# Hop 2 of a graph network: 12 of 52 edge rounds from a stored float32 weight matrix

## The chip, the cores and the metric

The kernel runs on one core of one Trainium2 chip. The metric is the device time of one launch in microseconds (us). The core has TensorE (PE in the rows, with PEld for its weight loads), VectorE (DVE), ScalarE (ACT), GpSimd (POOL) and SyncE (SP, which only issues DMAs here). Times below come from the profiler; a line number such as L594 is a line of the kernel before.

## The reference

Two layers of graph network, attention and experts work on 3,125 nodes of 256 features. What matters here is the first graph part: two hops of a normalised adjacency with 53,125 weighted edges, sorted by destination.

```python
deg  = segment_sum(w, dst)                    # w: edge weights
dinv = where(deg > 0, rsqrt(max(deg, 1e-12)), 0)
norm = dinv[src] * w * dinv[dst]
h = x
for _ in range(K_HOPS):                       # 2 hops, ALPHA = 0.5
    msg = segment_sum(norm[:, None] * h[src], dst)
    h = (1.0 - ALPHA) * msg + ALPHA * x
h = relu(h) @ W.T + b
```

A later layer sums `h[src]` over the same edges without weights.

## The kernel before

The edges are cut into 416 tiles of 128 edges, eight tiles to a round, 52 rounds to a hop. Node rows lie in 25 tiles of 128 rows; `AT` in SBUF holds the transposed sums, 2 x 128 features by nodes.

**A round.** GpSimd fetches the 128 source rows of a tile with one indirect DMA of 128 KB (`gather_pass`, L509). VectorE writes a one-hot matrix of 128 edges by 80 destinations, scaled by the edge weight (`one_hots`, L727). TensorE multiplies the one-hot by the rows, eight tiles into one PSUM bank (L594). ScalarE copies the round's sums out (`sums_out`, L1330), TensorE turns them in slot 4 of the next round (`turn`, L566) and VectorE adds them to a window of `AT` (`window_sum`, L740). The fetched rows have 16 places, two rounds. This wait sets the pace between GpSimd and TensorE:

```python
for k in range(U):
    if r >= RING[h]:
        pool.wait_ge(product_done[h], r * U + k + 1)
    gather(src_i[:, r * U + k:r * U + k + 1], r % RING[h], k)
```

**The count matrix.** Beside both hops the kernel builds a dense bfloat16 matrix of edge counts for the later layer, in 8 slabs of 26 pieces (a piece, or sub, is two tiles of edges, 20 destinations wide). Per sub VectorE writes two cell matrices of 128x500 (`cells_of`, L1755), ScalarE two source one-hots with two instructions each (`sources_of`, L1321 and L1323), TensorE multiplies them (`build_tile`, L938), and VectorE adds the 128x500 result to the slab in SBUF (`add_cells`, L1765). SyncE stores each full slab of 2,550 KB to DRAM (L228) before VectorE clears it for the next (L1776). Slabs 0 to 3 are built beside hop 1, slabs 4 to 7 beside hop 2. `subs_of(h, r)` says which subs a round builds: three a round in nine of twelve rounds.

**Other work beside the hops.** Beside hop 1 TensorE multiplies keys and values (L902, L912), which ScalarE copies out (L1342, L1343) and VectorE normalises (L1618 to L1625). Beside hop 2 it makes one attention product per node tile (L991), which VectorE adds (L1817).

**Between and behind the hops.** After hop 1 VectorE closes the sums (`close_hop`, L1667), TensorE turns them into rows (L984), ScalarE scales them into `N` (L1353), and SyncE writes them to the DRAM table that hop 2's gathers read. After hop 2 `close_hop` runs again.

**What orders the work.** Every engine's program is written out by hand; engines wait on semaphores. Within a round TensorE has slots k = 0 to 7, one per tile, and a dictionary by (r, k) says what else it does in a slot (`with_build`). VectorE's round in `add_pass` is: one-hots of the next round, the sums of the first sub and the cells of the third (`mid`), `window_sum` of the round before, then `build_round` and the rest.

Of the kernel before, what the change touches and what calls it, by code (L numbers as in the profile page):

```python
# [33 lines left out]
P = 128  # L34
# [6 lines left out]
U = 8  # L41
# [24 lines left out]
RING = {1: 2, 2: 2, 3: 2, 4: 2}  # L66
# [15 lines left out]


class Bank:
# [5 lines left out]
    def next(self):  # L90
        need = self.n + 1 - (len(self.banks) if self.writer else 0)
        if need > 0:
            self.eng.wait_ge(self.wait_on, need)
        bank = self.banks[self.n % len(self.banks)]
        self.n += 1
        return bank

# [19 lines left out]
def build(nc, a, out):  # L117
    with ExitStack() as ctx:
# [50 lines left out]
        adjacency = nc.dram_tensor("adjacency", (SLABS, P, T, SLABW), BF16, kind="Internal").ap()  # L169
        table = [nc.dram_tensor(f"table{i}", (NP, HID if i == 3 else D), F32, kind="Internal").ap()  # L170
# [7 lines left out]
        edges_loaded, dst_loaded = sem("edges_loaded"), sem("dst_loaded")  # L178
        wa_loaded = [sem("wa0_loaded"), sem("wa1_loaded")]
# [4 lines left out]
        idx_ready = [sem(f"idx_ready{h}") for h in range(4)]  # L184
        gathered = [[sem(f"gathered{h}_{k}") for k in range(RING[h + 1] * U // 2 if h < 2 else 2)] for h in range(4)]
        onehot_ready = [sem(f"onehot_ready{h}") for h in range(5)]
        product_done = [sem(f"product_done{h}") for h in range(5)]
        added = [sem(f"added{h}") for h in range(5)]
        pass_ready = [sem(f"pass_ready{h}") for h in range(5)]
# [13 lines left out]
        bias_loaded = sem("bias_loaded")  # L203
# [13 lines left out]
        sums_copied, sums_turned = sem("sums_copied"), sem("sums_turned")  # L217
        sums_cleared, scales_ready = sem("sums_cleared"), sem("scales_ready")
# [31 lines left out]
        iota500 = WB[:, 2310:2560].bitcast(F16)  # L250
        sums = WB[0:DEGW, 0:512].rearrange("p (b d) -> p b d", d=D)
# [114 lines left out]
        bdT = A2[:, 5120:5632].rearrange("p (j d) -> p j d", d=P)  # L366


        QUADS = -(-T // 4)
        TABLE_DMAS = [GROUPS, GROUPS, GROUPS]  # L370
# [21 lines left out]
        def _(sp):  # L392
# [3 lines left out]
            load(sp, AS[0:ROUNDS, 0:U * P].bitcast(I32), a["dst_rounds"], dst_loaded)  # L396
# [3 lines left out]
            load(sp, WA[:, 0:2048], a["wkvT"], wa_loaded[0])  # L400
            load(sp, WA[:, 2048:3072], a["wq"], wa_loaded[0])
            load(sp, WA[:, 3072:4096], a["woT"], wa_loaded[0])
            load(sp, WA[:, 4096:4608], a["wgT"], wa_loaded[0])
            load(sp, bias_b[:, :], a["L0_gnn_b"].partition_broadcast(P), bias_loaded)
            load(sp, mixb_b, a["L0_mix_b_out"].partition_broadcast(P), bias_loaded)
            load(sp, cols[:, 0:75], a["cols"], cols_loaded)
            for dst, src in ((wout1, "L1_mix_w_out"), (memk, "memk"), (memv, "memv"),
                             (WB[:, 2048:2304], "rw1"), (rw2, "L1_ffn_router_w2"), (b3, "L1_ffn_expert_b3")):
                load(sp, dst, a[src], wb_loaded)
            for dst, src in ((gout_b, "L1_mix_g_out"), (bout_b, "L1_mix_b_out"), (b2b_b, "L1_gnn_b2b")):  # L410
                load(sp, dst, a[src].partition_broadcast(P), wb_loaded)
# [1830 lines left out]
```

## Time and profile before

| what | value |
|---|---|
| median of 3 runs | 2937.07 us (2936.42 to 2938.73) |
| the profiled execution's own time | 2936.82 us |
| its span, first to last instruction | 2935.0 us |
| TensorE busy | 2452.3 us (84%) |
| VectorE / ScalarE / GpSimd busy | 1173.2 us (40%) / 798.3 us (27%) / 881.2 us (30%) |
| hop 1, first to last gather issue | 102.62 to 637.31 us |
| hop 2, first to last gather issue | 668.74 to 1188.52 us |

Busy shares of the whole span mix stages with different limits, so the two hops are read by themselves: which engine issues without pause there, and which ones wait for it.

### The profile page before, as it was taken

Reading aid. Unit: us, or ns where it says so; the run is one execution under the profiler, and the core shown is the slowest. Engines: PE = TensorE matmul, PEld = TensorE weight load, DVE = VectorE, ACT = ScalarE, POOL = GpSimd, SP = SyncE. Lnnn points to the kernel's source line nnn. Section 1 sums busy time; section 2 is a strip of 40 time slices with the busy share of each in tenths; the row PEclk is TensorE's granted clock in tenths of the full one; section 3 lists DMA queues with packets and bytes.
Section 4 is the critical chain, followed back from the end, with each engine's and each line's share of the span. In section 5 each row is a group of like instructions: output and inputs, shape, how many; then the busy total and the mean of one; then the engine's idle time right before and its main releaser. Section 6 shows DMA issues by size and latency. Waiting matters only on the chain.

```text
span 2935.0 us, 31427 instructions
## 1 busy us (share of the span) xinstructions
PE 2452.3 (84%) x10808; PEld 1507.9 (51%) x10808; DVE 1173.2 (40%) x3101; ACT 798.3 (27%) x1924; POOL 881.2 (30%) x919
## 2 busy tenths in 40 slices
PE   4587777765676666689979998999999998999999
PEld 3344444433333333467735564555555556566665
DVE  8686666746465554532672313150000004121221
ACT  0563453523242432133231104320000021423222
POOL 1477777756777777120030000120000000000000
PEclk9899999978888987679989999999999999989999
DMA  3334434343434444010022210032111000000001
GB/s 101 98 98 139 140 104 140 106 135 113 141 105 142 126 120 140 25 56 1 29 75 80 84 58 29 33 108 65 50 50 51 29 1 22 1 11 11 11 11 44
DMA packets 77692, 211.73 MB, mean 72 GB/s; under 512 B 16493, under 2 KB 33893, under 8 KB 76121
## 3 DMA queue, kind: packets, MB, share of 16 engines
q0 software_dynamic: 40800, 111.47, 13.0%
q1 hardware_dynamic: 36729, 98.17, 10.2%
q8 instruction: 93, 1.52, 0.2%
q14 instruction: 70, 0.57, 0.1%
HBM read 169.10 MB, written 40.47 MB: 71 GB/s over the span
## 4 chain that ended last, share of the span: by engine, by line
PE 64%; DMA 13%; DVE 8%; POOL 6%; issue 6%; ACT 2%; DVEq 1%; ACTq 0%; POOLq 0%
PE ps L1174 16%; PE ps L1210 14%; DMA rows<-table,src_i 13%; PE ps L1146 7%; PE ps L594 7%; POOL rows L509 6%; PE ps L1268 5%; PE ps L1039 3%; PE ps L1050 3%; PE ps L1230 1%; PE ps L875 1%; PE ps L1068 1%; PE ps L938 1%; PE ps L1005 1%; DVE onehot L727 1%
## 5 line engine op out<-in xcount | busy, mean ns | idle before, releaser
L509 POOL DMA_INDIRECT rows<-table,src_i x832 | 803.5, 966 | 360.5 <-issue 263.6
L594 PE MATMUL ps<-rows,onehot 128*80 128x256 f32 x1664 | 533.0, 427 | 311.0 <-DMA rows<-table,src_i 246.5
L594 PEld LDWEIGHTS ps<-rows,onehot 128*80 128x80 f32 x1664 | 247.4, 166 | 562.8 <-issue 399.4
L1174 PE MATMUL ps<-AS,WA 128*128 128x400 f32 (+1 forms) x768 | 259.5, 501 | 11.8 <-ACT NN L1446 5.1
L1446 ACT ACTIVATE AS<-ps,small 128x400 f32<-128x400 f32 (+1 forms) x224 | 131.2, 586 | 334.3 <-PE ps L1174 334.3
L727 DVE TENSOR_SCALAR onehot<-iota_w,rel,wgt 128x80 f32<-128x80 f32 x848 | 212.2, 342 | 11.0 <-PE ps L594 7.6
L1174 PE MATMUL ps<-NN,WA 128*128 128x400 f32 (+1 forms) x640 | 213.5, 495 | 1.0 <-ACT rows L1459 0.7
L1174 PEld LDWEIGHTS ps<-AS,WA 128*128 128x128 f32 x768 | 148.7, 194 | 121.5 <-issue 5.8
L1765 DVE TENSOR_TENSOR NN<-NN,ps 128x500 f32 x208 | 140.5, 675 | 168.8 <-PE ps L938 154.9
L1321 ACT ACTIVATE NN<-WB,AS 128x128 bf16<-128x128 f16 x416 | 163.2, 392 | 104.5 <-PE ps L938 103.8
L2180 DVE SCALAR_TENSOR_TENSOR X<-ps,WA,X 128x256 f32<-128x256 f32 x150 | 72.6, 484 | 272.1 <-PE ps L1268 272.1
L938 PE MATMUL ps<-NN 128*128 128x500 bf16 x416 | 165.4, 398 | 14.8 <-DVE NN L1765 7.5
L1323 ACT ACTIVATE NN<-NN,ones 128x128 bf16<-128x128 bf16 x416 | 167.0, 402 | 13.4
L1174 PEld LDWEIGHTS ps<-NN,WA 128*128 128x128 f32 x640 | 122.4, 192 | 88.9 <-issue 1.5
L1446 ACT ACTIVATE NN<-ps,small 128x400 f32<-128x400 f32 (+1 forms) x64 | 37.3, 585 | 476.3 <-PE ps L1174 476.3
L2124 DVE SCALAR_TENSOR_TENSOR AS<-ps,small,AS 128x408 f32 x32 | 20.3, 643 | 347.3 <-PE ps L1210 346.5
L1210 PE MATMUL ps<-WA,NN 128*128 128x408 bf16 x768 | 137.1, 336 | 0.0
L1210 PE MATMUL ps<-onehot,NN 128*128 128x408 bf16 x768 | 136.1, 336 | 0.0
L1268 PE MATMUL ps<-WA,AS 128*128 128x256 f32 x600 | 135.5, 388 | 0.0
L1755 DVE TENSOR_SCALAR NN<-WB,AS 128x500 bf16<-128x500 f16 x416 | 130.5, 369 | 0.3
L740 DVE TENSOR_TENSOR AS<-AS,ps 128x160 f32 x104 | 33.2, 320 | 228.5 <-PE ps L566 210.4
L1268 PEld LDWEIGHTS ps<-WA,AS 128*128 128x128 f32 x600 | 104.1, 192 | 31.4 <-issue 13.0
(362 smaller groups left out, 3162.3 us busy)
## 6 DMA issues: line engine op xcount, KB each, us to landing
adjacency<-NN SPq DMA_DIRECT2D x8, 2550.0 KB, 9.3
onehot<-adjacency SPq DMA_DIRECT2D x40, 510.0 KB, 3.6
WA<-adjacency SPq DMA_DIRECT2D x40, 510.0 KB, 3.6
rows<-table,src_i POOLq DMA_INDIRECT x832, 2.7
table<-NN SPq DMA_DIRECT2D x10, 640.0 KB, 3.3
table<-WA SPq DMA_DIRECT2D x25, 256.0 KB, 2.0
WA<-in_experts SPq DMA_DIRECT2D x6, 768.0 KB, 4.3
table<-AS SPq DMA_DIRECT2D x5, 640.0 KB, 6.0
```

Source lines behind the costliest of these rows:

```text
L509: nc.gpsimd.indirect_dma_start(slot_of(h, j, k), None, table[h - 1][:, :], bass.IndirectOffsetOnAxis(index, 0)).then_inc(gathered[h - 1][( ...
L594: nc.tensor.matmul(EDGE[j][0:DEGW, 0:D], onehot[:, j * U + k, 0:DEGW], slot_of(h, j, k), start=(k == 0), stop=(k == U - 1)).then_inc(produ ...
L727: nc.vector.tensor_scalar(onehot[:, buffer * U + k, 0:width], iota_w[:, 0:width], rel[:, bass.ds(c, 1)], wgt[:, bass.ds(c, 1)], ALU.is_equ ...
L938: nc.tensor.matmul(build_bank(s)[:, 0:CELLS], sources_in[:, n % CELL_RING, :], cells[:, n % CELL_RING, :], start=(j == 0), stop=(j == 1)). ...
L1146: mm = nc.tensor.matmul(slab_banks(b)[c][:, 0:SLABW], rows16, pieces[i % 4][:, n, :], start=(t == 0 and part == 0), stop=(t == T - 1 and p ...
L1174: mm = nc.tensor.matmul(o[:, 0:n.stop - n.start], weights[:, k, c * P:(c + 1) * P], src[:, k, n], start=(k == 0), stop=(k == chunks - 1))
L1210: mm = nc.tensor.matmul(banks[c][:, 0:SLABW], hidden16(t)[:, part, f], pieces[i % 4][:, n, :], start=(t == 0 and part == 0), stop=(t == T ...
L1268: mm = nc.tensor.matmul(o[:, 0:D], h2[:, k, t * P:(t + 1) * P], w[:, 2, k, :], start=(k == 0), stop=(k == KC - 1))
L1321: nc.scalar.activation(hot, iota500[:, 0:P], ACT.Abs, scale=-1.0, bias=source_in[:, n:n + 1]).then_inc(source_step, 1)
L1323: nc.scalar.activation(hot, hot, ACT.Relu, scale=-1.0, bias=ones[:, 0:1]).then_inc(sources_ready, 1)
L1446: nc.scalar.activation(dst[:, c, n], o[:, 0:n.stop - n.start], ACT.Relu, bias=bias[:, c:c + 1]).then_inc(pa_free, 1)
L1765: nc.vector.tensor_tensor(part, part, build_bank(s)[:, 0:CELLS].rearrange("p (t n) -> p t n", n=SUBW), ALU.add).then_inc(slab_added, 1)
```

## The change

In hop 2, the edge rounds 0, 2, ..., 22 (12 of 52, `DENSE_ROWS`) are no longer gathered. Their edges come from a float32 weight matrix: for each of their 48 subs ("weighted" subs) hop 1 builds, beside the count matrix, a 128x500 block of edge weights and stores it in DRAM.

- **Hop 1** takes the subs in another order (`build_order`, weighted and unweighted ones mixed), in 10 rounds a slab (`SLAB_ROUNDS`). For each tile of a weighted sub VectorE makes one more matrix (source one-hot times the leading bfloat16 part of the weight), ScalarE two more (the two other parts), and TensorE three more 128x500 products into bank `TA[2]`; ScalarE copies the finished block out and SyncE stores it (256,000 bytes, 48 times).
- **Hop 2** has 40 gathered rounds. Beside them TensorE multiplies the hop's rows, kept in SBUF (`hop_rows`), by the stored blocks: 4 groups of 12 subs, each 25 node tiles by 2 halves, 128x240 float32, 50 products a group (`weighted_product`), six or seven a round. SyncE brings the blocks back in 20 loads of 614,400 bytes in runs of 400 bytes, three buffers. When a group is done, VectorE adds its 12 subs to `AT` one after the other (`take_weighted`, in rounds 10, 19, 28 and 37). The slabs of the count matrix start at rounds 1, 11, 21, 31 and take 8 rounds each.
- The rows after hop 1 go to places beside `N`, in six table stores. Nine weight loads for later layers move from the start to behind hop 2. If an edge round doesn't fit the dense form, a general pass does hop 2 (`GENERAL2`); it has no turns with these inputs.

```diff
+DENSE_GROUPS, GROUP_ROUNDS = 4, 3
+DENSE = DENSE_GROUPS * GROUP_ROUNDS
+DENSE_ROWS = [2 * i for i in range(DENSE)]
+SPARSE_ROWS = [r for r in range(ROUNDS) if r not in DENSE_ROWS]
...
+        SLAB_STARTS = {1: [2, 14, 27, 39], 2: [1, 11, 21, 31]}
+        SLAB_ROUNDS = {1: [3, 2, 3, 2, 3, 3, 2, 3, 2, 3], 2: [3, 3, 4, 3, 3, 3, 4, 3]}
...
+        STEPS_PER_ROUND = [7, 6, 6, 6, 6, 6, 6, 7]
+        GROUP_PERIOD, FIRST_DENSE = 9, 2
...
+        TAKE_ROUNDS = {FIRST_DENSE + g * GROUP_PERIOD + len(STEPS_PER_ROUND): g for g in range(DENSE_GROUPS)}
...
# gather_pass
-            for r in range(ROUNDS):
+            for r, row in enumerate(fast_rows(h)):
...
-                    gather(src_i[:, r * U + k:r * U + k + 1], r % RING[h], k)
+                    gather(src_i[:, row * U + k:row * U + k + 1], r % RING[h], k)
...
# build_tile, TensorE
+                    if weighted(s):
+                        pe.wait_ge(weights_copied, weights_before(s))
...
+                if weighted(s):
+                    for part in range(3):
+                        mm = nc.tensor.matmul(TA[2][:, 0:CELLS], weighted_in[:, (2 * weights_before(s) + j) % CELL_RING, part, :],
+                                              cells[:, n % CELL_RING, :], start=(j == 0 and part == 0), stop=(j == 1 and part == 2))
+                mm.then_inc(built, 1)
...
# sources_of, ScalarE
+                        if weighted(s):
+                            act.wait_ge(sources_ready, made_by(s, j, 2) - 2)
...
+                            for part in (1, 2):
+                                nc.scalar.activation(weighted_in[:, m % CELL_RING, part, :], hot, ACT.Identity,
+                                                     scale=part_w[:, of_tile, part:part + 1]).then_inc(sources_ready, 1)
...
+                    act.wait_ge(built, 2 * subs[i] + 2)
+                    if done >= W_STAGED:
+                        act.wait_ge(weights_stored[done % W_STAGED], 16 * (done // W_STAGED))
+                    nc.scalar.copy(weights_out[:, done % W_STAGED, :], TA[2][:, 0:CELLS]).then_inc(weights_copied, 1)
...
# cells_of, VectorE
+                    if weighted(s):
+                        of_tile = 2 * WEIGHT_SUBS.index(ORDER[s]) + j
+                        nc.vector.tensor_scalar(weighted_in[:, (2 * weights_before(s) + j) % CELL_RING, 0, :], iota500[:, 0:P],
+                                                source_in[:, tile:tile + 1], part_w[:, of_tile, 0:1], ALU.is_equal, ALU.mult).then_inc(cells_ready, 1)
...
# weighted_product, TensorE
+                mm = nc.tensor.matmul(TA[2][:, c * GROUPW:(c + 1) * GROUPW].rearrange("p (s n) -> p s n", n=SUBW),
+                                      hop_rows(t)[:, c * P:(c + 1) * P], cols, start=(step == 0), stop=(t == T - 1),
+                                      skip_group_check=True)
...
# take_weighted, VectorE
+                    at = dve.value_load(weight_base[0:1, n:n + 1], min_val=0, max_val=WIDE - SUBW)
...
+                    if n:
+                        dve.wait_ge(weighted_added, n)
...
+                    nc.vector.scalar_tensor_tensor(out=win, in0=new, scalar=dense_ok, in1=win,
+                                                   op0=ALU.mult, op1=ALU.add).then_inc(weighted_added, 1)
...
# sync
+            while loads or slabs:
+                if loads and (not slabs or loads[0][0] < slabs[0][0]):
+                    load_weights(loads.pop(0)[1])
+                else:
+                    store_slab(SLABS // 2 + slabs.pop(0)[1])
```

How the change moves instructions, at the three places that the prediction speaks of; the rows are the programs' own order, and their line numbers are those of the program they come from.

GpSimd, the gather pass of hop 2. Before, L509 is the gathers, with a register load ahead and the branch of a pass that has no turns here behind:

```order
L506 TENSOR_LOAD degree_passes_i
L506 ISA x2
L509 DMA rows<-table,src_i 128x256 x416
L519 COMPARE_AND_BRANCH
L520 UNCONDITIONAL_BRANCH
```

Now, with L636 the gathers and L674 the register load of the general pass:

```order
L648 UNCONDITIONAL_BRANCH
L636 DMA rows<-table,src_i 128x256 x320
L674 TENSOR_LOAD general_i
L674 ISA x2
L675 COMPARE_AND_BRANCH
```

The pass is 96 gathers shorter; that of hop 1 keeps its 416.

TensorE, round 2 of hop 1, the first with builds. Before: L594 is a tile of edges, L938 a build, L902 keys and values, L566 the turn.

```order
L594 MATMUL ps<-rows,onehot 80x256
L938 MATMUL ps<-NN 128x500
L594 MATMUL ps<-rows,onehot 80x256
L566 MATMUL ps<-ident,WB 128x80 x2
L938 MATMUL ps<-NN 128x500
L594 MATMUL ps<-rows,onehot 80x256
L902 MATMUL ps<-WA,NN 128x512
L938 MATMUL ps<-NN 128x500
```

The same stretch now: L728 is the tile of edges, L1092 the build, L1096 its three weight products, L1054 keys and values, L698 the turn.

```order
L1092 MATMUL ps<-NN 128x500
L1096 MATMUL ps<-NN,WB 128x500 x3
L728 MATMUL ps<-rows,onehot 80x256
L698 MATMUL ps<-ident,WB 128x80 x2
L1092 MATMUL ps<-NN 128x500
L728 MATMUL ps<-rows,onehot 80x256
L1054 MATMUL ps<-WA,NN 128x512
L1092 MATMUL ps<-NN 128x500
L728 MATMUL ps<-rows,onehot 80x256
L1092 MATMUL ps<-NN 128x500
L1096 MATMUL ps<-NN,WB 128x500 x3
```

Each tile of a weighted sub has three products behind its build; here the first and the third sub of the round are weighted.

VectorE, late in hop 2, between the cells of the next round's first two subs and its slab sums. Before: L1755 cells, L727 the one-hots of a round, L1760 and L1765 a sub's register load, wait and sum.

```order
L1765 TENSOR_TENSOR NN<-NN,ps 128x25x20
L1755 TENSOR_SCALAR NN<-WB,AS 128x500 x4
L727 TENSOR_SCALAR onehot<-iota_w,rel,wgt 128x80 x8
L1760 TENSOR_LOAD late_offset
L1760 ISA x2
L1765 ISA
```

Now, in gathered round 37: L1980 cells, then `take_weighted` (L2052 register load, L2060 wait and sum; four rows, twelve times over), of which the second fence has the last sum, and then L865, the one-hots of round 39, and L1990 and L1995, a sub's load, wait and sum.

```order
L1980 TENSOR_SCALAR NN<-WB,AS 128x500 x4
L2052 TENSOR_LOAD WB
L2052 ISA x2
L2060 ISA
L2060 SCALAR_TENSOR_TENSOR AS<-ps,small,AS 128x2x20
```

```order
L2060 SCALAR_TENSOR_TENSOR AS<-ps,small,AS 128x2x20
L865 TENSOR_SCALAR onehot<-iota_w,rel,wgt 128x80 x8
L1990 TENSOR_LOAD late_offset
L1990 ISA x2
L1995 ISA
L1995 TENSOR_TENSOR NN<-NN,ps 128x25x20
L1980 TENSOR_SCALAR NN<-WB,AS 128x500 x2
```

All twelve sums stand between the cells of round 38's first two subs and the one-hots of round 39.

## Rows read from the trace of the kernel before

**Rows 1.** Timeline of GpSimd, hop 2: start us, length us, engine, line, instruction [idle before]

```profile
668.74 0.94 POOL L509 DMA_INDIRECT rows<-table,src_i  x1 [30.49 <-issue]
...
1188.52 0.95 POOL L509 DMA_INDIRECT rows<-table,src_i  x1 [0.30 <-PE ps L594]
```

**Rows 2.** Waits of GpSimd, whole span: total us, times, longest us

```profile
POOL rows L509 <- PE ps L594: 96.9, 318, 0.3
```

**Rows 3.** Busy time by stretch (us, instructions), then granted clock, DMA share, GB/s

```profile
668.70:1189.50 520.80, 340.88 (x1258) 189.19 (x1259) 274.55 (x819) 171.19 (x473) 394.31 (x416) 0.85 0.41 125
102.60:638.30 535.70, 397.00 (x1568) 219.89 (x1567) 345.66 (x969) 228.15 (x610) 409.22 (x416) 0.93 0.40 122
```

**Rows 4.** The same view, 78 us of hop 1 without a slab store

```profile
270.00:348.00 78.00, 61.86 (x250) 33.28 (x250) 55.74 (x161) 42.03 (x115) 59.11 (x63) 0.98 0.36 105
```

**Rows 5.** Waits of TensorE in hop 1, 142 to 262 us

```profile
PE ps L594 <- DMA rows<-table,src_i: 20.5, 19, 5.9
```

**Rows 6.** Waits of TensorE in hop 2, 800 to 920 us

```profile
PE ps L594 <- DMA rows<-table,src_i: 34.6, 30, 6.6
PE ps L594 <- DVE onehot L727: 6.0, 4, 1.6
```

**Rows 7.** Timeline of TensorE in hop 1 (first two) and hop 2

```profile
293.49 0.38 PE L938 MATMUL ps<-NN 128*128 128x500 bf16 x1
293.70 0.60 PE L594 MATMUL ps<-rows,onehot 128*80 128x256 f32 x2
...
798.02 1.03 PE L991 MATMUL ps<-WA,NN 128*128 128x256 f32 x4
798.89 0.59 PE L594 MATMUL ps<-rows,onehot 128*80 128x256 f32 x2
```

**Rows 8.** Groups by line and shape, 142 to 622 us: busy, mean ns | idle before

```profile
L1323 ACT ACTIVATE NN<-NN,ones 128x128 bf16<-128x128 bf16 x204 | 81.9, 402 | 6.6
L1342 ACT COPY AS<-ps 128x512 f32<-128x512 f32 x48 | 28.1, 585 | 169.6 <-PE ps L902 169.6
```

**Rows 9.** Timeline of VectorE in hop 1

```profile
155.52 1.47 DVE L1672 TENSOR_TENSOR X<-X,bias_b 128x1280 f32<-128x1280 f32 x1
...
162.18 1.25 DVE L1755 TENSOR_SCALAR NN<-WB,AS 128x500 bf16<-128x500 f16 x4
```

**Rows 10.** Timeline of GpSimd, the gathers issued beside them

```profile
155.79 2.02 POOL L509 DMA_INDIRECT rows<-table,src_i  x1 [0.31 <-issue]
...
163.10 0.94 POOL L509 DMA_INDIRECT rows<-table,src_i  x1 [0.30 <-issue]
```

**Rows 11.** DMA issues: instruction, count, KB each, median us to landing

```profile
adjacency<-NN SPq DMA_DIRECT2D x8, 2550.0 KB, 9.3
...
rows<-table,src_i POOLq DMA_INDIRECT x832, 2.7
table<-NN SPq DMA_DIRECT2D x10, 640.0 KB, 3.3
```

**Rows 12.** Chain of waits, a gather that lands during a slab store (start us, us)

```profile
782.66 9.16 DMA rows<-table,src_i
```

**Rows 13.** Timeline of VectorE in hop 2: sums with register loads between

```profile
817.05 1.95 DVE L727 TENSOR_SCALAR onehot<-iota_w,rel,wgt 128x80 f32<-128x80 f32 x8
...
821.03 0.32 DVE L740 TENSOR_TENSOR AS<-AS,ps 128x160 f32 x1
821.85 0.68 DVE L1765 TENSOR_TENSOR NN<-NN,ps 128x500 f32 x1 [0.50 <-PE ps L938]
823.03 0.68 DVE L1765 TENSOR_TENSOR NN<-NN,ps 128x500 f32 x1 [0.50 <-DVE NN L1765]
```

**Rows 14.** Timeline of VectorE at hop 2's end: the last window sum, `close_hop`

```profile
1195.85 0.32 DVE L740 TENSOR_TENSOR AS<-AS,ps 128x160 f32 x1 [4.58 <-PE ps L566]
1197.15 1.49 DVE L1667 TENSOR_TENSOR AS<-AS,VB 128x1280 f32<-128x1280 f32 x1 [0.63 <-DVE base_i L762]
```

More of the change, by code:

```diff
@@ L81, with build_order, weights_before @@
 assert SLABS * SLAB_SUBS == SUBS
+DENSE_GROUPS, GROUP_ROUNDS = 4, 3
+DENSE = DENSE_GROUPS * GROUP_ROUNDS
+DENSE_ROWS = [2 * i for i in range(DENSE)]
+SPARSE_ROWS = [r for r in range(ROUNDS) if r not in DENSE_ROWS]
+SPARSE = len(SPARSE_ROWS)
+GROUP_SUBS = 4 * GROUP_ROUNDS
+WEIGHT_SUBS = [4 * r + q for r in DENSE_ROWS for q in range(4)]
+WEIGHTS = len(WEIGHT_SUBS)
+GROUPW = GROUP_SUBS * SUBW
+W_STAGED, W_PIECES = 2, 3
+GENERAL2 = 5
+def build_order():
+    order = []
+    for b in range(SLABS):
+        subs = range(b * SLAB_SUBS, (b + 1) * SLAB_SUBS)
+        with_weights = [s for s in subs if s in WEIGHT_SUBS]
+        counted = [s for s in subs if s not in WEIGHT_SUBS]
+        done = 0
+        for i in range(SLAB_SUBS):
+            if done * SLAB_SUBS < i * len(with_weights) + len(with_weights) // 2 and done < len(with_weights):
+                order.append(with_weights[done])
+                done += 1
+            else:
+                order.append(counted[i - done])
+    return order
+ORDER = build_order()
+assert sorted(ORDER) == list(range(SUBS))
+def weights_before(q):
+    return len([s for s in ORDER[:q] if s in WEIGHT_SUBS])
 class Bank:
@@ L96, in next, with use @@
         return bank
+    def use(self, banks):
+        if self.writer:
+            self.eng.wait_ge(self.wait_on, self.n)
+        self.banks = banks
 class Steps:
@@ L598, in product_pass @@
                     side.get((r, k), lambda: None)()
-            turn(ROUNDS - 1)
+            turn(rounds - 1)
+            if h == 2:
+                return
             with pe.If(windows > 1):
@@ L946, in both @@
                             side[r, k]()
[L947 to L948 removed]
+                        subs = subs_of(h, r)
+                        for i, q in enumerate(subs):
+                            if 0 <= last_slot(h, r, i) - k <= 1:
+                                build_tile(h, q, 1 - (last_slot(h, r, i) - k))
                     return both
@@ L1571, in degrees @@
                 dve.sem_inc(degree_ready, 1)
+                by_row = wparts[:, 0:2 * U * DENSE, :].rearrange("p (r n) s -> p r n s", n=2 * U)
+                for part in range(3):
+                    st.add(nc.vector.tensor_copy(part_w[:, :, part].rearrange("p (r n) -> p r n", n=U), by_row[:, :, 0:U, part]))
+                st.settle()
             shift = sc[:, 200:200 + T]
```

296 lines of the change are left out of this document (216 added, 80 removed).

## Prediction, written before the change was run

> **What bounds the kernel now.** I read four views of the two hops. First the timeline of GpSimd: in hop 2 the first gather is issued at 668.74 us and the last at 1188.52 [rows 1], 415 steps in 519.78 us, so 1.2525 us a gather and 10.02 us a round of eight. Then its waits: it stood 318 times behind a TensorE product, never longer than 0.3 us [rows 2], which is also the idle time ahead of a gather that waited for nothing [rows 10]. So GpSimd issues without a pause, and the hop lasts as long as its 416 gathers. The third view confirms it from the other side: TensorE waits 20.5 us in 120 us of hop 1 and 34.6 us in 120 us of hop 2 for gathered rows [rows 5, 6]. The fourth, busy time by stretch, gives what is left elsewhere: in hop 2 TensorE is busy 341 of 521 us, VectorE 275, ScalarE 171; in hop 1 397, 346 and 228 of 536 [rows 3].
>
> How far may another engine fall behind before GpSimd notices? There are 16 places for gathered rows, 16 x 1.25 = 20 us; a gather needs 1.25 us to issue and 2.7 us to land [rows 11]. That leaves TensorE about 16 us. A gather that lands after 9.16 us beside a slab store [rows 12] fits in, and indeed never stopped GpSimd.
>
> **The change, part by part.** The sum is made against the profiled execution: span 2935.0 us, own time 2936.8, which is 0.3 us under the median.
>
> *Gathers removed.* 96 of hop 2's 416 gathers go: 96 x 1.2525 = **-120.2 us**, if GpSimd stays the one that sets the pace.
>
> *Hop 1, TensorE.* Each weighted sub adds 6 products of 128x500. One starts 0.21 us ahead of its follower when they run back to back [rows 7], so 48 x 6 x 0.21 = 60 us, 17.6 us of it in slab 0 (14 weighted subs). TensorE had 20.5 us of waiting for gathers in that stretch [rows 5]: covered, with 3 us to spare and the 16 us above. Between 0 and the whole 60 us I take 0, because the nearest row is the waiting.
>
> *Hop 1, ScalarE.* A weighted sub adds four activations of 0.40 us and a copy of at most 0.59 us [rows 8], 2.2 us; 14 of them make 31 us in slab 0's ten rounds. To ScalarE's 43% [rows 3] that adds 31 of 100 us: 74%, in order, with TensorE waiting for it in slots 2 to 7 and in the turn of slot 4. Its waits for keys and values were 170 of 480 us [rows 8], and these shrink first. Cost 0; if the cover is gone, the first rival.
>
> *Hop 1, VectorE.* 96 more one-input operations; 128x500 of the same kind take 1.25 us for four [rows 9], so under 0.31 us each, 30 us over hop 1 against 190 us in which it idles [rows 3]. Cost 0. Do they hold GpSimd? A sum of two SBUF tensors does: the gather beside L1672 took 2.02 us instead of 0.94 [rows 9, 10]. The one-input cell operations don't: the gather beside four of them took 0.94 [rows 9, 10]. The new operations and the new sums, one of whose inputs is PSUM, are of the second kind. The Trainium skill (SBUF — State Buffer, "Who interferes with whom") says that `tensor_scalar` can enter a two-port mode in which GpSimd is fully blocked. By that, each new operation would add its length to the hop, the third rival; the trace doesn't agree for the existing form.
>
> *Hop 2, TensorE.* In 120 us it waited 34.6 us for gathers and 6.0 for one-hots [rows 6], so it works 79.4 us in 12 rounds, 6.6 us a round. Four float32 passes of 256 columns take 0.87 us, two products [rows 7]; one of 240 columns then takes about 0.41 us, and 200 make 82 us, 2.0 us a round over 40 rounds. The 104 subs and 25 attention products now share 40 rounds instead of 52: 0.6 subs x 2 x 0.21 and 0.14 x 0.87, another 0.4 us. Together **9.0 of 10.0 us**: hidden, but with 1.0 us a round to spare.
>
> *Hop 2, `take_weighted`.* Twelve sums in a row, each with a register load ahead. From one sum to the next such a pair takes 0.82 us after a short sum and 1.18 after a long one [rows 13]; with the short one 12 x 0.82 = 9.8 us, four times. VectorE's one-hots and cells queue behind it, so in the next round TensorE waits up to some 7 us in slot 6 for cells. That is inside the 16 us, and 9 rounds with 1.0 us to spare win it back. Cost 0 inside the hop.
>
> *The end of hop 2.* Here it comes onto the path. Call the last gather's start E. Before, `close_hop` began at 1197.15, E + 8.6 us [rows 1, 14]. Now slab 7's last sub is built in round 38 of 0 to 39, and VectorE may not go on until that slab's store has landed. Round 37's last product is at about E - 16; then a slab sum (1.18), four cells (1.2), the take (9.8), one-hots of round 39 (1.95), a sum (1.18) and cells of the third sub (0.6) bring VectorE to E; window sum, two more sums and the wait for the last build between them, E + 3.2. The store needs 0.4 us to issue and 9.3 to land [rows 11]: E + 12.9. That is **+4.3 us** on E + 8.6. Bounds: 0 if the take is short, 10 if TensorE ends late.
>
> *DMA.* The 48 stores of 256 KB in hop 1 are a tenth of a slab store each. In hop 2, 19 loads of 614 KB in 400-byte runs join. Gathers alone kept the DMA engines 0.36 busy, with slabs 0.41 [rows 3, 4]; of 401 us that is 144 and, for the same four slabs, 26 us, which leaves 231, or 12.2 us a load. A table store moves 640 runs of 1 KB in 3.3 us [rows 11], so 1,536 shorter runs take at most 7.9 us if a short run costs no more than a long one. Each load is asked for about 30 us before its use. Cost 0. The Trainium skill (DMA: Bandwidth & Descriptors, "Specifications") says that below 512 bytes a transfer falls under line rate; no row here shows a run that short. Short runs at a higher price are the fourth rival.
>
> *The rest.* Nine weight loads move behind hop 2, to a queue that has nothing urgent for over 100 us; the six table stores end in a shorter one, worth 0 to -1 us; a few short VectorE operations in hop 1's first rounds hide under the gathers. Together 0.
>
> Sum: 2936.8 - 120.2 + 4.3 = **2820.9, forecast 2821 us**.
>
> **Rivals.**
> 1. *Hop 1's three engines, waiting for each other in order, need more than a round.* For: TensorE keeps 3 us in slab 0, and a weighted sub is a longer chain (ScalarE's one-hot, two scaled copies, four products, a copy before the bank is free). Against: 16 us of places, and gap rounds without builds, where they win back some 3 us each. With 12 us in each building round, slab 0 loses 10 x 2 - 16 = 4 us, slab 1, after two gaps, 20 - 6 = 14, slab 2, after three, 20 - 9 = 11: 29 us, **2850**. It decides from about 11.3 us a round.
> 2. *TensorE or VectorE bounds hop 2.* For: 9.0 of 10.0 us before any stall of the takes. With 11 us a round, 40 - 16 = 24 us, **2845**.
> 3. *The new one-input operations hold GpSimd.* 96 x up to 0.36 us = 35 us, **2856**. Against it stands [rows 9, 10].
> 4. *The short runs fill the DMA engines, and gathers wait for them in hop 2.* At twice the bound above, 15.8 us a load, the hop lasts 144 + 26 + 19 x 15.8 = 470 us, 69 more, **2890**. From 18.3 us a load the kernel is slower than before; at 24 us (three times a 1-KB run) 19 x 24 + 170 = 626 us, 225 more than the forecast, **3046**. Against: bytes as such are few, 29 GB/s beside 125 [rows 3].
>
> That the change doesn't do what it says is excluded by the 320 gathers in the second pass.
>
> **How the numbers follow.** Forecast case 2811 to 2830: 0.66. Rival 1, 2830 to 2860: 0.17. Rival 2: 0.07. Rival 3: 0.03. Rival 4: 0.07, of which 0.04 is slower than before. The low end, 2811, is the forecast less the 4.3 us of the store, 1 us of the table and 4 us of errors in the step; the high end, 2858, takes in rivals 1 to 3 at their prices. A measurement of this kernel tells 0.2% (about 6 us) from no change; only rival 4 can come near or over the old time: faster 0.95, same 0.01, slower 0.04.
>
> **What would show it.** Right: 736 gathers; GpSimd's waits for TensorE still 0.3 us each in both hops, hop 1 again about 535 us from first to last gather, hop 2 about 400; TensorE's waits for gathers in hop 1 down to some 5 us in 120; four stretches of 10 us of `take_weighted`; and ahead of the last `close_hop` a wait for the slab store. Wrong: GpSimd waiting microseconds for products in hop 1 (rival 1) or hop 2 (rival 2), gathers over 1 us long beside the new operations (rival 3), landings far over 9 us (rival 4).

## The result, and the profile after

| | before | changed |
|---|---|---|
| median, measured beside each other | 2937.08 us (4 runs, 2936.42 to 2938.73) | 2829.55 us (4 runs, 2825.64 to 2830.45) |
| ratio, 95% interval | | 0.9631 [0.9614, 0.9647] |
| the profiled execution, its span | 2936.82, 2935.0 us | 2825.64, 2823.9 us |

The time lies inside the range of 2811 to 2858 us and 8.6 us above the forecast of 2821.0. It is only just inside the forecast case of 2811 to 2830 us: two of the four runs lie above that. No rival came at its price, 2845 us or more, but one sign of rival 2 did, in small: GpSimd waited once more than a microsecond for a product in hop 2. What is left to explain is which terms of the sum carry the 8.6 us. The span behind the first gather (at 102.6 us in both), cut at the instructions that the prediction used (first and last gather of each hop, first `close_hop`, first gather of the experts' weights):

| stretch (us) | before | sum of the prediction | changed | off by |
|---|---|---|---|---|
| hop 1, first to last gather | 534.69 | 534.69 | 535.00 | +0.3 |
| to the first gather of hop 2 | 31.43 | 31.43 | 30.64 | -0.8 |
| hop 2, first to last gather | 519.78 | 399.58 | 403.34 | **+3.8** |
| last gather to `close_hop` | 8.63 | 12.9 | 15.42 | **+2.5** |
| to the experts' first gather | 82.44 | 82.44 | 81.53 | -0.9 |
| to the end | 1655.4 | 1655.4 | 1655.3 | -0.1 |

Two stretches are off, and both are in hop 2. The timeline of GpSimd in the changed kernel (start us, length us, idle time ahead in brackets) answers to [rows 1]; its waits for TensorE in the whole span (total us, times, longest us) to [rows 2]:

```profile
668.27 0.94 POOL L636 DMA_INDIRECT rows<-table,src_i  x1 [29.71 <-DMA table<-WB]
...
801.58 0.94 POOL L636 DMA_INDIRECT rows<-table,src_i  x1 [0.44 <-PE ps L728]
803.92 0.94 POOL L636 DMA_INDIRECT rows<-table,src_i  x1 [1.39 <-PE ps L728]
...
1071.61 0.95 POOL L636 DMA_INDIRECT rows<-table,src_i  x1 [0.30 <-PE ps L728]
```

```profile
POOL rows L636 <- PE ps L728: 73.8, 236, 1.4
```

The longest wait was 0.3 us before and is 1.4 us now. All waits over 0.31 us lie between 800 and 813 us; over the usual 0.30 they come to 2.0 us. The other 1.8 us of hop 2 are single gathers of up to 1.19 us in place of 0.95.

Busy time by stretch (hop 1, hop 2, slab 0 of hop 1; columns as in [rows 3]):

```profile
102.60:638.60 536.00, 442.43 (x1857) 251.37 (x1858) 365.15 (x1067) 315.40 (x850) 409.52 (x416) 0.94 0.48 146
668.20:1072.60 404.40, 322.75 (x1438) 226.28 (x1439) 256.68 (x751) 164.64 (x461) 305.06 (x320) 0.91 0.52 153
142.00:240.00 98.00, 86.26 (x378) 48.93 (x379) 78.86 (x220) 70.98 (x193) 75.77 (x74) 0.97 0.47 134
```

TensorE's waits in the whole of hop 2, 668 to 1075 us:

```profile
PE ps L728 <- DMA rows<-table,src_i: 36.1, 26, 6.7
PE ps L1170 <- DVE AS L2060: 29.5, 3, 12.3
PE ps L728 <- DVE onehot L865: 9.9, 4, 8.2
PE ps L1092 <- DVE NN L1995: 3.9, 2, 3.7
PE ps L1092 <- DVE NN L1980: 3.1, 7, 0.9
PE ps L1092 <- issue: 2.7, 3, 1.4
```

The second line is one that the prediction did not have: three times TensorE stands at a weighted product (L1170) until a sum of `take_weighted` (L2060) is done. Here is the first of the three, on VectorE and then on TensorE:

```profile
783.91 4.31 DVE L2004 MEMSET NN<- 128x5100 f32 x1 [1.01 <-issue]
788.26 1.13 DVE L1980 TENSOR_SCALAR NN<-WB,AS 128x500 bf16<-128x500 f16 x4
789.30 0.25 DVE L2060 SCALAR_TENSOR_TENSOR AS<-ps,small,AS 128x40 f32 x1
...
797.32 0.26 DVE L2060 SCALAR_TENSOR_TENSOR AS<-ps,small,AS 128x40 f32 x1 [0.49 <-DVE AS L2060]
```

```profile
784.69 0.63 PE L728 MATMUL ps<-rows,onehot 128*80 128x256 f32 x2 [1.65 <-DMA rows<-table,src_i]
797.63 1.17 PE L1170 MATMUL ps<-AS 128*128 128x240 f32 x2 [12.31 <-DVE AS L2060]
798.59 1.06 PE L728 MATMUL ps<-rows,onehot 128*80 128x256 f32 x2
799.45 1.01 PE L1170 MATMUL ps<-AS 128*128 128x240 f32 x2
...
806.01 0.57 PE L1170 MATMUL ps<-AS 128*128 128x240 f32 x2
```

All four groups of weighted products use one PSUM bank, `TA[2]`. The first product of group 1 stands in slot 0 of round 11, right behind the tile of that slot, and VectorE empties the bank only at the end of its own round 10, here behind the clearing of slab 5 (L2004). So TensorE stands for 12.31 us, and then two products take 1.01 us where a little later they take 0.57. The view by stretch shows why: granted clock 0.50 (1.2 GHz) behind the wait, 1.00 (2.4 GHz) from 804 us on.

```profile
797.60:803.20 5.60, 5.57 (x14) 3.91 (x15) 1.87 (x8) 0.60 (x2) 3.71 (x4) 0.50 0.33 94
804.00:811.00 7.00, 7.00 (x36) 5.39 (x35) 4.23 (x11) 3.40 (x10) 5.28 (x6) 1.00 0.31 85
```

The end of hop 2 is the other place. The chain of waits of the changed kernel there (start us, us, what), and SyncE's issue of slab 7's store:

```profile
1071.61 9.23 DMA rows<-table,src_i
1080.97 1.98 PE ps L728 x4
1082.98 0.38 ACT WB L1542
1083.40 0.54 PE ps L698 x2
...
1084.70 0.40 DVE AS L879
...
1087.03 1.50 DVE AS L1888
```

```profile
1071.26 0.33 SPq L276 DMA_DIRECT2D adjacency<-NN  x1
```

The store starts 0.35 us ahead of the last gather. That gather lands after 9.23 us, TensorE waits 6.48 us for it, and turn, window sum and `close_hop` follow. The prediction had `close_hop` wait for the store. It does not: the store lands 9.76 us after its issue, at 1081.02 us, when the last rows are there too (1080.84).

### The profile page after: what moved, and what is told of

Read it like the earlier page. It is cut to its first block, busy times and chain, and to the rows that moved or that the text cites. A ratio compares the mean times of both kernels' runs of the same rounds, so it can differ in the third digit from the quotient of the medians.

```text
span 2823.9 us, 32847 instructions
## 1 busy us (share of the span) xinstructions
PE 2481.9 (88%) x11280; PEld 1575.7 (56%) x11280; DVE 1175.6 (42%) x3135; ACT 879.0 (31%) x2152; POOL 792.2 (28%) x823
## 3 DMA queue, kind: packets, MB, share of 16 engines
q0 software_dynamic: 36192, 98.88, 12.2%
## 4 chain that ended last, share of the span: by engine, by line
PE 73%; DVE 10%; DMA 5%; issue 4%; ACT 4%; POOL 3%; DVEq 1%; ACTq 0%; SPq 0%; POOLq 0%
PE ps L1365 17%; PE ps L1401 14%; PE ps L1337 7%; PE ps L728 7%; DMA rows<-table,src_i 5%; PE ps L1459 5%; PE ps L1230 3%; POOL rows L636 3%; PE ps L1241 3%; PE ps L1170 2%; PE ps L1092 2%; PE ps L1096 1%; PE ps L1054 1%; PE ps L1421 1%; PE ps L1026 1%
## 5 line engine op out<-in xcount | busy, mean ns | idle before, releaser
L636 POOL DMA_INDIRECT rows<-table,src_i x736 | 714.6, 971 | 333.1 <-issue 229.6
L728 PE MATMUL ps<-rows,onehot 128*80 128x256 f32 x1472 | 444.3, 400 | 124.3 <-DMA rows<-table,src_i 89.7
L728 PEld LDWEIGHTS ps<-rows,onehot 128*80 128x80 f32 x1472 | 221.2, 157 | 286.3 <-issue 172.5
L1995 DVE TENSOR_TENSOR NN<-NN,ps 128x500 f32 x208 | 140.0, 673 | 143.7 <-PE ps L1092 82.7
L865 DVE TENSOR_SCALAR onehot<-iota_w,rel,wgt 128x80 f32<-128x80 f32 x744 | 186.0, 341 | 14.1 <-PE ps L728 11.8
L1092 PE MATMUL ps<-NN 128*128 128x500 bf16 x416 | 158.2, 380 | 24.9 <-DVE NN L1980 9.2
L1517 ACT ACTIVATE NN<-NN,ones 128x128 bf16<-128x128 bf16 x416 | 167.1, 402 | 13.5
L1980 DVE TENSOR_SCALAR NN<-WB,AS 128x500 bf16<-128x500 f16 x416 | 132.6, 363 | 0.9 <-PE ps L1092 0.6
L1459 PEld LDWEIGHTS ps<-WA,AS 128*128 128x128 f32 x600 | 103.9, 191 | 31.6 <-issue 13.1
L2045 DVE TENSOR_TENSOR X<-X,ps 128x256 f32<-128x256 f32 x100 | 41.2, 417 | 161.6 <-PE ps L1421 112.3
```

Of the source, the lines that this page charges most:

```text
L636: nc.gpsimd.indirect_dma_start(slot_of(h, j, k), None, table[h - 1][:, :], bass.IndirectOffsetOnAxis(index, 0)).then_inc(gathered[h - 1][( ...
L728: nc.tensor.matmul(EDGE[j][0:DEGW, 0:D], onehot[:, j * U + k, 0:DEGW], slot_of(h, j, k), start=(k == 0), stop=(k == U - 1)).then_inc(produ ...
L865: nc.vector.tensor_scalar(onehot[:, buffer * U + k, 0:width], iota_w[:, 0:width], rel[:, bass.ds(c, 1)], wgt[:, bass.ds(c, 1)], ALU.is_equ ...
L1092: mm = nc.tensor.matmul(build_bank(s)[:, 0:CELLS], sources_in[:, n % CELL_RING, :], cells[:, n % CELL_RING, :], start=(j == 0), stop=(j == 1))
L1459: mm = nc.tensor.matmul(o[:, 0:D], h2[:, k, t * P:(t + 1) * P], w[:, 2, k, :], start=(k == 0), stop=(k == KC - 1))
L1517: nc.scalar.activation(hot, hot, ACT.Relu, scale=-1.0, bias=ones[:, 0:1]).then_inc(sources_ready, 1)
```

## The experiments

Every kernel is the changed one with the edit shown. a0 to e3 ran on one chip one after the other, then e4, d1, d2 and d4, then f1 and e2_again; the kernel before took 2936.88, 2939.99 and 2936.75 us beside them, so across the three groups the ratios compare, not the medians. The last three columns are from each run's profile, in us.

| run | median us | ratio [95%] | hop 2, first to last gather | store minus last gather | last gather to `close_hop` |
|---|---|---|---|---|---|
| a0 | 2829.66 | 0.9634 [0.9621, 0.9647] | 403.96 | +0.14 | 15.46 |
| e1_slab7_early | 2822.93 | 0.9614 [0.9601, 0.9627] | 402.98 | -14.82 | 8.93 |
| e2_takes_early | 2822.54 | 0.9612 [0.9599, 0.9625] | 401.78 | +0.42 | 14.47 |
| e3_both | 2821.55 | 0.9610 [0.9597, 0.9623] | 400.12 | -2.64 | 12.55 |
| e4_store_first | 2820.49 | 0.9597 [0.9584, 0.9610] | 401.49 | -15.10 | 8.81 |
| d1_hop1_products_twice | 2839.74 | 0.9660 [0.9645, 0.9674] | 404.14 | +0.13 | 15.06 |
| d2_hop2_products_twice | 2867.52 | 0.9762 [0.9747, 0.9777] | 438.77 | +12.44 | 20.79 |
| d4_short_runs | 2827.19 | 0.9618 [0.9603, 0.9632] | 405.04 | +0.80 | 9.84 |
| f1_store_later | 2825.63 | 0.9619 [0.9606, 0.9632] | 404.37 | +3.81 | 13.53 |
| e2_again | 2823.20 | 0.9604 [0.9591, 0.9617] | 400.85 | +3.32 | 11.54 |

**a0: the change as it is.**

> The changed kernel as it is, for a second trace and more times. Both theories: 2829.5 us, give or take 2.5. Theory A (GpSimd runs out of places for rows where TensorE waits for the first take_weighted): the time between first and last gather of hop 2 is again above 319 x 1.2525 = 399.6 us, by 2 to 8 us, and the excess stands behind waits of GpSimd for TensorE at 795 to 815 us. Rival (scattered gathers held by VectorE's operations): the excess is 1.8 us of single long gathers everywhere, and no wait over 0.3 us.

Hop 2 took 403.96 us, with the waits again at 806.67 (1.18 us) and 814.86 (0.75 us): theory A for the place, though only 1.5 us of the excess of 4.4 us are such waits and most of the rest is single long gathers. This profiled run took 2831.53 us, 5.9 more than the first, and hop 2 explains 0.6 of that; its hop 1 took 536.70 us (1.7 more), the stretch between the hops 31.90 (1.3 more), that behind `close_hop` 83.5 (2.0 more). The kernel is the same, so this is the spread from run to run: over the profiles below (d1's left out) these three stretches together take 646.7 to 652.8 us; 648.5 in the one profile of before.

**e1: slab 7 a round earlier.**

> Slab 7 is built in rounds 30 to 37 of hop 2 in place of 31 to 38, all else as in the change. Theory A (the last gathers land late because slab 7's 2,550 KB store starts together with them): the last gathers' landing is again about 3 us, and close_hop begins 9 to 11 us after the last gather's start, where it was 15.4; 4.5 to 6.5 us less than a0. Rival (VectorE's row of work behind the fourth take_weighted sets the end, as the prediction had it): the fourth take now lies beside the store and close_hop stays at 13 us or later; under 2.5 us less than a0.

```diff
-SLAB_STARTS = {1: [2, 14, 27, 39], 2: [1, 11, 21, 31]}
+SLAB_STARTS = {1: [2, 14, 27, 39], 2: [1, 11, 21, 30]}
```

6.7 us less than a0 and `close_hop` 8.93 us after the last gather, both a shade better than expected, though the fourth take lay beside the store. The intervals of the two ratios overlap a little, but the slowest of the five runs (2825.33 us) is faster than the fastest of a0 (2827.12). The rival falls: VectorE's row of work is not what ends the hop.

**e2: takes a round earlier.**

> A group's 50 weighted products are put into 7 rounds (8, then 7 a round) in place of 8, so that take_weighted comes one round earlier and a round without weighted products follows it. Theory A (TensorE stands 12 us at the first product of the next group, for the take of the group before, and GpSimd pays for what exceeds 16 us): TensorE's waits for take_weighted fall from 12.3, 5.0 and 12.2 us to under 3 us each, GpSimd has no wait over 0.3 us, hop 2 from first to last gather is 400 to 401.8 us (403.3 before), 2 to 4 us less than a0. Rival (7 products a round are too many for TensorE, 6.6 + 2.9 + 0.4 = 9.9 of 10.0 us): GpSimd waits in rounds 5 to 9 of each group and hop 2 is 404 us or longer.

```diff
-STEPS_PER_ROUND = [7, 6, 6, 6, 6, 6, 6, 7]
+STEPS_PER_ROUND = [8, 7, 7, 7, 7, 7, 7]
```

(and slots for seven and eight products a round). TensorE's waits in hop 2 of this run:

```profile
PE ps L1092 <- DVE NN L1995: 17.4, 3, 8.9
PE ps L728 <- DVE AS L879: 7.5, 2, 5.7
```

The wait of a weighted product for the take is gone altogether, GpSimd never waits over 0.31 us, and hop 2 is 401.78 us. VectorE's block is still seen, as waits of TensorE for builds and windows of up to 8.9 us, but these fit into the 16 us. So theory A for the place. In the profiles it is worth 2.2 us of hop 2. The 7.1 us by which the median lies under a0's are more than that: the profiled run took 2829.09 us, the other four 2822.29 to 2823.55, and what these had at the end of hop 2 this profile does not show. That is the question of e2_again.

**e3: both, with the slabs moved away from the takes.**

> Takes a round earlier as in e2, and slabs 5 to 7 built from rounds 12, 21 and 30, so that no slab store lies beside a take or beside the last gathers. Theory A: the two gains add: hop 2 from first to last gather 400 to 401.8 us, close_hop 9 to 11 us behind the last gather's start, together 6 to 10 us less than a0, about 2821 us. Rival: the slabs, now one round apart, make VectorE wait for a slab's store ahead of its clearing, TensorE falls over 16 us behind, and hop 2 is 404 us or longer.

```diff
-2: [1, 11, 21, 31]
+2: [1, 12, 21, 30]
```

(and e2's edit). The best hop 2 of all, 400.12 us, but `close_hop` at 12.55 us, not at 9 to 11: a miss. The take of round 36 held up the cells of slab 7's last subs, TensorE waited 10.65 us for them, and so the store started only 2.64 us ahead of the last gather. It still held back the rows.

**e4: the last take left behind slab 7.**

> As e3 (weighted products in 7 rounds, slabs 5 to 7 from rounds 12, 21, 30), but the last take_weighted, for which no next group waits, stays in round 37, behind the last sums of slab 7. Theory A (in e3 the take of round 36 held up slab 7's last cells by 10.7 us, so that its store started 2.6 us ahead of the last gather and again delayed its landing): the store starts 10 us or more ahead of the last gather, close_hop begins 9 to 9.5 us after the last gather's start (12.6 in e3), and the time is 2 to 4 us under e3, about 2818.5 us. Rival (the end is set by VectorE's chain, whatever the store does): close_hop at 12 us or later, the time that of e3.

```diff
-TAKE_ROUNDS = {FIRST_DENSE + g * GROUP_PERIOD + len(STEPS_PER_ROUND): g ...
+TAKE_ROUNDS = {FIRST_DENSE + g * GROUP_PERIOD + len(STEPS_PER_ROUND) + (g == DENSE_GROUPS - 1): g ...
```

(and e3's edits). Chain of waits at the end of hop 2:

```profile
1071.52 3.69 DMA rows<-table,src_i
1075.35 1.08 PE ps L728 x4
1080.33 1.50 DVE AS L1888
```

The store started 15.1 us ahead of the last gather, which lands after 3.69 us; `close_hop` is back at 8.81 us, near the 8.6 of the kernel before [rows 1, 14], and the rival falls. This is the version with the lowest ratio; its interval, 0.9584 to 0.9610, lies below that of the change. It is not told apart from e3 by the times (the intervals overlap), so the 2 to 4 us under e3 are not shown.

**f1: the opposite way, the store later.**

> The change as it is, but SyncE holds slab 7's store back until the last gathered rows have landed: a later store, which close_hop still has to wait for. Theory A (a store of 2,550 KB that starts within about 3 us before or 0.5 us after the last gathers holds their rows back until it is done; in the run d4, where it started 0.8 us after the last gather, it held nothing back): the last rows land about 3 us after their issue, TensorE's wait for them falls from 6.5 us to about 1 us, the store starts 2.7 to 4 us after the last gather and close_hop follows its landing, 12.4 to 14 us after the last gather's start in place of 15.4; 1.4 to 3 us less than a0. Rival (the last rows are late for a reason of their own): TensorE still waits 6 us or more for them, the store comes on top, close_hop at 18 us or later, 3 us or more above a0.

```diff
+if b == SLABS - 1:
+    sp.wait_ge(gathered[1][U - 1], len(SPARSE_ROWS) // 2 * 32)
 load(sp, adjacency[b], slab, slab_stored)
```

```profile
1072.46 3.74 DMA rows<-table,src_i
...
1076.27 9.63 DMA adjacency<-NN
...
1085.99 1.50 DVE AS L1890
```

With the later store the end is 1.9 us shorter than a0's: the last rows land after 3.74 us, TensorE no longer waits for them, and now `close_hop` does wait for the store, 13.53 us after the last gather. Only the store's start was changed here, so its hold on the rows is what made them late. The ratios alone (0.9619 against 0.9634, with overlapping intervals) do not tell the two kernels apart for certain. An end that waits for the store is the one that the prediction described, with 12.9 us.

**e2_again.**

> The kernel of e2 once more, for its profile: there the profiled run took 2829.1 us and the four others 2822.3 to 2823.6. Theory A (the end of hop 2 has two outcomes, by whether slab 7's store starts some tenths of a us ahead of or behind the last gather): most runs 2822 to 2824 us, and a profile of such a run shows the store 0.5 us or more behind the last gather and close_hop 9.5 to 11 us after the last gather's start, where the slower one has 14.5. Rival (the 6 us lie elsewhere, in hop 1 or behind hop 2): the tail is 14 to 15.5 us in this profile too.

Its five runs took 2818.5 to 2824.2 us, only two of them 2822 to 2824, and in the profile the store starts 3.32 us behind the last gather, `close_hop` at 11.54 us (0.54 above what was expected) in place of 14.47. The 2.9 us between the two tails and 0.9 us in hop 2 make 3.8 of the 5.2 us between the two profiled runs; the rest is in hop 1 (1.2). So the end of hop 2 does come out differently from run to run of one kernel, as theory A says, though its numbers were missed. Much of what e2 gains on a0 is then this end and not the wait for the take: against a0's profile, this one has 3.1 us less from first to last gather and 3.9 us less from there to `close_hop`.

**d1: hop 1's weight products twice.**

> Each of hop 1's three weight products is run twice (the stored weights come out doubled, so that hop 2's dense sums are too large): 60 us more on TensorE in hop 1, 17.6 of them in slab 0. Theory A (the additions to hop 1 are hidden, and slab 0 is the only place without reserve: there TensorE no longer waits for gathered rows at all): slab 0 falls behind by 14 to 18 us, about the 16 us of the row places, and the later slabs have 11 to 19 us of waiting each to give; hop 1 grows by 0 to 8 us, with GpSimd's waits for products between 180 and 280 us only. Rival (hop 1's three engines already stand at the edge in every slab): hop 1 grows by 20 us or more, with waits of GpSimd in all four slabs.

```diff
-for part in range(3):
+for part in range(6):
```

(with `part % 3` for the operand). Hop 1 took 544.89 us, 8.2 more than a0's (9.9 more than the first profile's) and so just over the 8 expected. TensorE's busy time there rose by 45 to 48 us (487.8 against 442.4 and 439.4), not by the 60 expected. GpSimd's waits are no longer than 1.81 us, at 159 to 247 us and, against the expectation, again at 341 to 374 us (slab 1). So the work that the change adds was hidden with room: as much again costs 8 to 10 us, of which slab 1 bears a part.

**d2: hop 2's weighted products twice.**

> Each of hop 2's 200 weighted products is run twice (dense sums doubled): 82 us more on TensorE. Theory A (TensorE works 8 to 9 of the 10 us of a round, so GpSimd sets the pace by 1 to 2 us a round only): 2 us more a round pass the limit, GpSimd waits for products through all four groups, and hop 2 from first to last gather is 425 to 445 us in place of 403 to 404. Rival (the float32 products mostly run under other work, and TensorE has far more room): hop 2 under 412 us.

```diff
-mm = nc.tensor.matmul(TA[2]..., start=(step == 0), stop=(t == T - 1))
+for again in range(2):
+    mm = nc.tensor.matmul(TA[2]..., start=(step == 0 and again == 0), stop=(t == T - 1 and again == 1))
```

GpSimd's waits for TensorE in the whole span, against the 73.8 of the change:

```profile
POOL rows L636 <- PE ps L728: 114.7, 252, 11.7
```

Hop 2 is 438.77 us, 35 more than a0's and inside the 425 to 445 expected, but not in the way expected. Up to `close_hop` TensorE's busy time is 393.7 us against 327.1 in the first profile, so 200 more products cost it 67 us, not 82. In the first thirteen rounds, the whole first group among them, GpSimd waits no longer than the usual 0.3 us (its waits from 668 to 797 us):

```profile
POOL rows L636 <- PE ps L728: 9.5, 31, 0.3
```

It falls behind where TensorE stands at the bank for a take (12.7, 11.7 and 13.5 us). Rounds 13, 14, 22, 23, 31 and 32, right behind these, carry 28 of some 37 us of GpSimd's waits over 0.3 us. The second and third stand come through in large part, as here the third:

```profile
1013.75 0.95 POOL L636 DMA_INDIRECT rows<-table,src_i  x1 [11.72 <-PE ps L728]
```

So the doubled products alone do not make TensorE set the pace. They take the spare time with which it wins a stand back, and the 16 us are used up when the next one comes.

**d4: the weight loads in runs of 200 bytes.**

> Each load of stored weights is cut into two of half its columns, so that the same bytes come in twice as many runs of 200 bytes (3,072 for a piece). Theory A (the short runs are cheap: the loads land after 4.8 us, and a DMA engine that is busy half of the time has room): the two halves land within 10 us, no wait of TensorE for weights appears, hop 2 and the time stay within 2 us of a0 (2829.7 us). Rival (price by runs, the DMA engines near their limit): gathers land late, GpSimd waits, hop 2 is 410 us or longer.

```diff
-load(sp, weight_pieces[i % W_PIECES], weight_piece(i), weights_loaded[i % W_PIECES])
+for at in (0, half):
+    load(sp, weight_pieces[i % W_PIECES][:, :, at:at + half], weight_piece(i)[:, :, at:at + half], ...)
```

(and TensorE waits for both halves). 400 us of hop 2 by stretch, of the change and then of d4 (next to last number: DMA share):

```profile
670.00:1070.00 400.00, 320.15 (x1432) 224.69 (x1433) 254.10 (x743) 164.27 (x460) 301.69 (x317) 0.91 0.53 154
```

```profile
670.00:1070.00 400.00, 318.25 (x1428) 225.09 (x1428) 251.94 (x738) 163.88 (x460) 300.39 (x316) 0.91 0.57 153
```

Twice the runs raise the share by 0.04, 16 us over 19 loads: 0.8 us of the DMA engines' time a load. TensorE never waits for weights. By the ratios the time is 4.7 us under a0 (the intervals overlap), not within 2 us: a miss. In the profile the end of hop 2 makes the difference. The store happened to start 0.80 us behind the last gather and no longer held its rows back; `close_hop` waited for the store itself:

```profile
1074.41 8.95 DMA adjacency<-NN
...
1083.45 1.50 DVE AS L1890
```

## Why the prediction was right, step by step

- **The 96 gathers, -120.2 us.** GpSimd sets the pace, as said; measured -116.4. The missing 3.8 us are in the next two points.
- **`take_weighted`, 9.8 us four times, cost 0.** The length was right: 8.3 to 8.5 us three times, 12.8 for the third, which lies beside slab 6's store. The wait was not the one named. The step looked for VectorE's one-hots and cells being late in slot 6, and overlooked that the next group's first product needs the bank that the take empties: 12.3, 5.0 and 12.2 us of TensorE. "Inside the 16 us" failed once: the first take stands behind a slab's clearing, TensorE was already late by rows held up beside slab 4's store (it had waited 5.21 us for them), and behind the wait it ran at the lower clock. That cost 2.0 us, and e2 took it away. That the cost stayed near 0 was in part luck: in e1, d4 and f1 the third take too made GpSimd wait, at 983 to 990 us, though never over 1.0 us at a time.
- **One-input operations and GpSimd.** Rival 3 did not come: of the 65 gathers that overlap the new operation of hop 1 (L1983), 64 took 1.0 us together over the usual 0.95 each, and the other, 2.24 us long, lay beside a bias sum of two SBUF tensors. But "don't hold GpSimd" was read from one gather [rows 9, 10] and is too flat. Sorted by the operation that each overlaps most, the long gathers of hop 2 lie mostly beside runs of cells (1.3 us together) and window sums (0.6 us), as this one beside cells that began at 853.72 us:

```profile
853.77 1.19 POOL L636 DMA_INDIRECT rows<-table,src_i  x1 [0.30 <-PE ps L728]
```

  The Trainium skill (SBUF — State Buffer, "Who interferes with whom") lets such an operation, where it comes first, block GpSimd for its whole length. The trace shows 0.24 us here, beside 1.12 us of four cell operations, so about one operation's 0.26 us and not the run's length. Of the 109 gathers beside cells in hop 2, 84 took the usual time.
- **Hop 1, cost 0.** Right: 535.00 us against 534.69. TensorE's waits for gathers between 142 and 262 us fell from 20.5 [rows 5] to

```profile
PE ps L728 <- DMA rows<-table,src_i: 2.7, 1, 2.7
```

  (some 5 were foretold), and ScalarE was busy 71 of 98 us in slab 0, 72% (74%). d1 shows how much room was left beyond: as much work again is hidden but for 8 to 10 us, lost in slabs 0 and 1.
- **Hop 2, TensorE 9.0 of 10.0 us.** Too high. The six waits above come to 85 us, which leaves 319 us of 404, 8.0 us a round. Two terms of the sum were too large. A weighted product costs 0.33 us more of busy time in d2, not 0.41: 0.4 us a round. And the 6.6 us of the old work were read in a hop with a granted clock of 0.85; now it is 0.91, and TensorE stands idle for 85 of 404 us where it was 185 of 521. The mean of a tile's matmul in hop 2, two of which make a product, before and now:

```profile
L594 PE MATMUL ps<-rows,onehot 128*80 128x256 f32 x826 | 277.5, 446 | 185.4 <-DMA rows<-table,src_i 151.1 <-DVE onehot L727 33.3
L728 PE MATMUL ps<-rows,onehot 128*80 128x256 f32 x630 | 197.0, 402 | 46.5 <-DMA rows<-table,src_i 36.1 <-DVE onehot L865 9.9
```

  That is 44 ns less for each of the 16 of a round, up to 0.7 us as an estimate, since they overlap. So 2.0 us a round were to spare and not 1.0, and in the first rounds of d2 TensorE kept up even with twice the products: rival 2 was further off than it was priced.
- **The end of hop 2, +4.3 us.** The largest miss in kind: +6.8 us, by another mechanism, so that the sign came out right was luck. The step let VectorE reach the store's issue at E + 3.2 and then wait for it. In the run the store was issued at E - 0.35: the take took 8.5 us in place of 9.8, and from the third sub's cells to the last slab sum 2.1 us passed in place of 3.2. What it cost was the rows of the last gathers, for whose landing the step used 2.7 us: 9.23 us, where e4 has 3.69. That is 5.5 of the 6.6 us between the ends of these two runs. The other 1.1 us are TensorE's and the turn's work behind the wait (1.98 and 0.54 us in place of 1.08 and 0.37), at a granted clock of 0.50 in place of 1.00 (this kernel, then e4):

```profile
1080.90:1084.00 3.10, 2.50 (x6) 1.14 (x6) 0.00 (x0) 0.37 (x1) 0.00 (x0) 0.50 0.00 0
1075.30:1077.30 2.00, 1.42 (x6) 0.72 (x6) 0.27 (x1) 0.37 (x1) 0.00 (x0) 1.00 0.00 0
```

  But [rows 12] had a gather that landed after 9.16 us beside a slab store; the prediction used that row for the middle of the hop, where 16 us cover it, and not for the end, where nothing does. Over the runs the time from last gather to `close_hop` follows the store's start, counted from the last gather: 8.8 and 8.9 us at -15; 12.6 at -2.6; 15.4, 15.5 and 15.1 between -0.4 and +0.1; 14.5 at +0.4; 9.8 at +0.8; 11.5 and 13.5 at +3.3 and +3.8. In the last three `close_hop` waits for the store itself, as the prediction had it (d2, whose slab 7 came late as a whole, at +12.4, has 20.8). The Trainium skill (DMA: Bandwidth & Descriptors, "Issuing engines are not separate DMA queues") says that DMAs of all issuing engines run on the same 16 DMA engines and interleave; 9.23 us against 3.69 for the same gather agree.
- **DMA, cost 0.** Right. The loads' share is 0.52 x 404 - 170 = 40 us (the 170 is the prediction's for gathers and slabs), 2.1 us a load against the bound of 7.9; they land after 4.7 to 4.9 us, as their issues show:

```profile
WB<-weights SPq DMA_DIRECT2D x7, 600.0 KB, 4.9
WA<-weights SPq DMA_DIRECT2D x7, 600.0 KB, 4.8
AS<-weights SPq DMA_DIRECT2D x6, 600.0 KB, 4.7
```

  Rival 4 would have needed 15.8.
- **The rest, 0.** Outside hop 2 the profiled run is 1.5 us under the sum; the median is 3.9 us above that run. a0's profile, at 2831.5 us, has 5 us more in hop 1, between the hops and behind `close_hop`, so most of that is likely there; it is not shown, since the slower of the four runs have no profile. What makes them vary was not tried.

In sum, of the 8.6 us between forecast and median, 2.5 are the end of hop 2, 2.0 the bank and 1.8 long gathers, less 1.5 outside hop 2; the other 3.9 are the distance of the profiled run from the median.

## What to carry to other kernels

Slack that hides a late transfer in the middle of a pass is not there for its last transfers: at a pass's end, ask what large DMA is under way beside the last small ones (here a store of 9 to 10 us), and move it ahead by more than its own length or, failing that, behind them. When a bank or buffer passes from one group to the next, look for the first instruction that needs it back, and leave a round between its emptying and that instruction. A hidden cost can be sized by doubling it, which shows what room was left; look also at where the lost time then lies, since in d2 most of it lay at the bank and not in the doubled work.

## What the runs showed of the hardware that was not expected

- Here the harm of a DMA to others hung on tenths of a us: started 0.42 us behind the last gather (e2), the 2,550 KB store still made TensorE wait 6.1 us for its rows; 0.80 us behind (d4), not at all. Each is one run.
- Sums with register loads between them slow down beside a slab store. From one sum of `take_weighted` to the next it is 0.75 us; in the third take, beside the store issued at 966.04 us, 1.33 to 2.12 us for five steps, without a releaser in the trace:

```profile
968.32 0.26 DVE L2060 SCALAR_TENSOR_TENSOR AS<-ps,small,AS 128x40 f32 x1 [1.11 <-issue]
969.69 0.26 DVE L2060 SCALAR_TENSOR_TENSOR AS<-ps,small,AS 128x40 f32 x1 [1.11 <-issue]
```

  Over the profiles of all runs, the twelve takes that lie beside a slab store are 11.1 to 13.1 us long and the other 32 are 8.1 to 9.2. What in such a step is held up was not tried.
- The wait of 12.31 us cost TensorE twice: the granted clock was 0.50 (1.2 GHz) for the 5.6 us behind it, in which its work took nearly twice as long. The wait of 6.48 us for the last rows cost 1.1 us more in the same way.
